# A decoder layer on eight cores: a copy of turned attention blocks moved ahead of the row maxima on VectorE, and value weights scaled by GpSimd

## The chip, the cores and the metric

One Trainium2 chip, eight cores. Each core runs the same program on its own sequence (batch of 8, one row of the batch per core); no data passes between cores. The time is the device time of the slowest core, in microseconds (us); the median of the runs is compared.

## What is computed

One pre-norm decoder layer, S = 256 tokens, D = 128 features, H = 16 heads of 8 features, all in float32:

```python
x = x + self_attention(layernorm(x))          # causal; softmax * resid_gain + skip_gain * eye - centre_gain * uniform
x = x + cross_attention(layernorm(x), ctx, ctx, mask)   # q, k, v from one KAN layer, rope on q and k
x = x + ffn(layernorm(x))                     # down(silu(gate(x)) * up(x)), int weights / 127

def kan_linear(x, base_w, spline_w, spline_scaler):
    base = silu(x) @ base_w.T
    bases = b_splines(x, grid)                # 8 cubic B-spline planes
    sw = spline_w * spline_scaler[..., None]
    return base + bases @ sw.T

scores = q @ k.T / sqrt(8) + mask; attention = softmax(scores); out = attention @ v
```

In the self attention each head's three gains multiply what comes of the values, so the kernel folds them into three copies of the value weights: `wv` (resid), `wv_centre`, `wv_skip`, each the 128x128 value weight with the 8 columns of a head multiplied by that head's gain.

## The kernel before, in words

Each engine has its instructions written out by hand in one order; semaphores tie them together, so an instruction that waits holds back all that stands behind it on its engine.

Attention works in units of one score bank (128 queries x 512 scores). A unit u goes through: scores on TensorE (`pe_scores`, two units at a time), the row maxima on VectorE (`dve_max`, L442 in the self attention, L475 in the cross attention, where the same instruction also adds the mask), the exponentials on ScalarE (`act_exp`, L335), four transposes of 128x128 on TensorE (`pe_turn`, L346) into one of two banks, a copy of the turned 128x512 block to SBUF (`act_copy`, L356, or `dve_copy`, L360), and the product with the values (`pe_values`, L375). The self attention has 12 units, the cross attention 16. Every odd unit of the cross attention is copied by VectorE, every even one by ScalarE. The two turn banks alternate, so `pe_turn(u)` waits for the copy of unit u-2. Score banks are four, so the scores of u wait for the exponentials of u-4.

In the cross attention TensorE's order is turn(0), turn(1), scores(4,5), turn(2), turn(3), scores(6,7), turn(4), turn(5), scores(8,9), values, and so on (L1019 to L1031): after each odd turn(u) come the scores of u+3 and u+4. VectorE's order (L1141 to L1146) is max(u), and behind it, for even u from 4 on, copy(u-3).

Value weights: VectorE multiplies them (`value_weights`, L1057 to L1063, called at L1099) after the two `queries_out` and ahead of the first four maxima of the self attention. They need the load of `attn_w`. TensorE's `values()` (L848) waits for them, then come the mean products (L857, L858, need the load of `uniform`), 12 warm-up matmuls that compute nothing (L958, `warm_up`, recorded at L183), turn(0), the extra products (L863, L864), and turn(1). ScalarE meanwhile goes from the keys (L719) through the spline steps of ctx (L510 to L528) to exponentials(0), waits for the mean products, copies values and means out (L724, L729), and does exponentials(1), a tanh (L504), exponentials(2), the copy of the extra products (L733), exponentials(3).

GpSimd casts two constants (`causal_b`, L681, is the last), and then scales the spline weights of the KAN layer: 24 multiplications of 128x384 (L686), 8 additions (L692), the base weights (L704 to L709), and at the end the weights of the output KAN layer, `kan_wo`: one of L711 and eight of L713. It starts when `scaler(1)` and the first half of the splines of ctx, `splines(1,0)`, have landed.

All loads are issued by SyncE into one queue, in this order: x, consts, causal, scaler(1), ctx_t, splines(1,0), attn_w, uniform, scaler(2), the other splines, base, scaler(0), rope, mask, out_w, ffn.

Layer norm 2 of the second token tile ends with L248 (`norm_xn`, both operands in SBUF, result in SBUF); behind it on VectorE stands L532 (`dve_silu` of ctx, again all in SBUF), for which TensorE's last products of ctx wait, and behind these stands the transpose of `norm_xn` on TensorE.

Of the kernel before, what the change touches and what calls it, by code (L numbers as in the profile page):

```python
# [16 lines left out]
CORES, S, D, H = 8, 256, 128, 16  # L17
P = 128
NT = S // P
HD = D // H  # L20
# [71 lines left out]
def build(nc, a, out):  # L92
    with ExitStack() as ctx:
        def sb(name, shape, dt=F32):
            return ctx.enter_context(nc.sbuf_tensor(name, shape, dt))

        def sem(name):
            return ctx.enter_context(nc.semaphore(name))
# [7 lines left out]
        banks = [ctx.enter_context(nc.psum_tensor(f"bank{n}", [P, 512], F32)) for n in range(8)]  # L106
# [20 lines left out]
        attn_w = sb("attn_w", [P, 2 * D + 3 * H])  # L127
        vw, w_proj = attn_w[:, 0:D], attn_w[:, D:2 * D]
        gains = attn_w[:, 2 * D:].rearrange("p (n h) -> p n h", n=3)
        uniform = sb("uniform", [P, NT, S])  # L130
        causal_f = sb("causal_f", [P, P])
        ctx_t = sb("ctx_t", [P, S])
# [14 lines left out]
        wv = sb("wv", [P, D])  # L147
        wv_centre = sb("wv_centre", [P, D])
        wv_skip = sb("wv_skip", [P, D])

        def kan_w(n, c):
# [6 lines left out]
        ld = {n: sem("ld_" + n) for n in ("x", "consts", "attn", "uniform", "causal", "ctx", "base",  # L158
                                          "rope", "mask_q", "out", "ffn")}
# [5 lines left out]
        small_w = sem("small_w")  # L165
# [14 lines left out]
        def warm_up(pe, n, bank):  # L180

            for _ in range(n):
                nc.tensor.matmul(bank[:], idle_in[:, 0:P], idle_in[:], start=True, stop=True, skip_group_check=True)  # L183
# [295 lines left out]
        class Splines:  # L479
# [83 lines left out]
            def pe_wait(self, pe, t, n):  # L563
# [3 lines left out]
                else:  # L567
# [8 lines left out]
        cross = CrossAttention("cross", [(t, 2 * pair + lane, part) for t in range(NT) for pair in range(2) for part in range(2) for lane in range(2)],  # L576
                               [0, 5, 1, 4] * 4, [6, 7] * 8, "AD" * 8, [3, 3], [2, 2])
# [46 lines left out]
        h = [spl[:, 2, t].rearrange("p (f q) -> p f q", f=FT) for t in range(NT)]  # L624
# [10 lines left out]
        with nc.Block() as block:  # L635
            @block.sync
            def _(sp):
                sp.dma_start(x_in[:], a["x"]).then_inc(ld["x"], 16)
                sp.dma_start(consts[:], a["consts"]).then_inc(ld["consts"], 16)
                sp.dma_start(causal_f[:], a["causal"]).then_inc(ld["causal"], 16)  # L640

                def load_scaler(r):
                    sp.dma_start(scaler[:, r], a["scaler"][:, r]).then_inc(ld_scaler[r], 16)

                def load_splines(r, c):
                    sp.dma_start(spl[:, r, c * 4:c * 4 + 4].rearrange("p c o -> p (c o)"), a["spline"][:, r, c]).then_inc(ld_spl[r][c], 16)

                load_scaler(1)
                sp.dma_start(ctx_t[:], a["ctx_t"]).then_inc(ld["ctx"], 16)
                load_splines(1, 0)  # L650
                sp.dma_start(attn_w[:], a["attn_w"]).then_inc(ld["attn"], 16)
                sp.dma_start(uniform[:].rearrange("p t q -> p (t q)"), a["uniform"]).then_inc(ld["uniform"], 16)
                load_scaler(2)
                load_splines(2, 0)
                load_splines(1, 1)
                load_splines(2, 1)
                sp.dma_start(base[:].rearrange("p r o -> p (r o)"), a["base"]).then_inc(ld["base"], 16)
                load_scaler(0)
                load_splines(0, 0)
                load_splines(0, 1)  # L660
                sp.dma_start(rope_c[:], a["rope"]).then_inc(ld["rope"], 16)
                sp.dma_start(mask_q[:].rearrange("p t k -> p (t k)"), a["mask_q"]).then_inc(ld["mask_q"], 16)
                sp.dma_start(out_w[:].rearrange("p c o -> p (c o)"), a["out_w"]).then_inc(ld["out"], 16)
                sp.dma_start(ffn_i[:].rearrange("p n f -> p (n f)"), a["ffn"]).then_inc(ld["ffn"], 16)
                for t in range(NT):
                    await_(sp, y_added, t)
                    sp.dma_start(out[t], x[:, t]).then_inc(stored.sem, 16)
                await_(sp, stored, NT - 1)

            @block.gpsimd  # L670
            def _(pool):

                for att in (self_att, cross):
                    nc.gpsimd.memset(att.v_aug[:], 0.0).then_inc(ones_set, 1)
                pool.wait_ge(ones_set, 2)
                for att in (self_att, cross):
                    nc.gpsimd.memset(att.v_aug[:, :, :, HD:HD + 1], 1.0).then_inc(ones_set, 1)
                pool.wait_ge(ld["consts"], 16)
                nc.gpsimd.tensor_copy(ident_b[:], ident)
                pool.wait_ge(ld["causal"], 16)  # L680
                nc.gpsimd.tensor_copy(causal_b[:], causal_f[:]).then_inc(cast, 1)  # L681

                def scale(r, c, dst, done):
                    pool.wait_ge(ld_scaler[r], 16)
                    pool.wait_ge(ld_spl[r][PLANE_ORDER.index(c) // 4], 16)
                    nc.gpsimd.tensor_tensor(dst, kan_w(r, c), scaler[:, r], ALU.mult).then_inc(done, 1)  # L686


                def sum_ctx(i, c):
                    pool.wait_ge(ctx_scaled, i + 1)  # L690
                    pool.wait_ge(ctx_v_scaled, i + 1)
                    nc.gpsimd.tensor_tensor(kan_w(1, c), kan_w(1, c), kan_w(2, c), ALU.add).then_inc(kan_w_ready[1], 1)  # L692

                for part in range(2):
                    planes = PLANE_ORDER[4 * part:4 * part + 4]
                    for c in planes:
                        scale(1, c, kan_w(1, c), ctx_scaled)
                    for n, c in enumerate(planes):
                        scale(2, c, kan_w(2, c), ctx_v_scaled)
                        if n:  # L700
                            sum_ctx(4 * part + n - 1, planes[n - 1])
                    sum_ctx(4 * part + 3, planes[3])
                pool.wait_ge(ld["base"], 16)
                nc.gpsimd.tensor_tensor(base[:, 1], base[:, 1], base[:, 2], ALU.add).then_inc(base_summed, 1)  # L704
                pool.wait_ge(base_summed, 1)
                nc.gpsimd.tensor_scalar(kan_w(1, NB), base[:, 1], 0.5, None, ALU.mult).then_inc(kan_w_ready[1], 1)
                for c in PLANE_ORDER:
                    scale(0, c, kan_w(0, c), kan_w_ready[0])
                nc.gpsimd.tensor_scalar(kan_w(0, NB), base[:, 0], 0.5, None, ALU.mult).then_inc(kan_w_ready[0], 1)  # L709
                pool.wait_ge(ld["out"], 16)  # L710
                nc.gpsimd.tensor_scalar(kan_wo[:, NB], out_w[:, NB], 0.5, None, ALU.mult).then_inc(out_w_ready, 1)  # L711
                for c in range(NB):
                    nc.gpsimd.tensor_tensor(kan_wo[:, c], out_w[:, c], out_w[:, KP], ALU.mult).then_inc(out_w_ready, 1)  # L713

            @block.scalar
            def _(act):
# [91 lines left out]
                v_to_sbuf()  # L808
                for u in range(1, 16):
                    cross.act_exp(act, u, -1.0)  # L810
                    if (u - 1) % 2 == 0:
                        cross.act_copy(act, u - 1)
                    if u == 11:
                        cross.act_values(act, 0)
# [25 lines left out]
            def _(pe):  # L840
# [114 lines left out]
                self_att.pe_scores(pe, (2, 3))  # L955
                values()
                mean_products()
                warm_up(pe, 12, banks[4])  # L958
                self_att.pe_turn(pe, 0)
                extras()  # L960
                await_(pe, ctx_kan.basis, 0)
# [57 lines left out]
                for u in range(16):  # L1019
# [4 lines left out]
                    if u in (5, 9, 13):  # L1024
                        n = (u - 5) // 4 * 2
# [28 lines left out]

            @block.vector
            def _(dve):
                def value_weights():  # L1057

                    dve.wait_ge(ld["attn"], 16)
                    for n, dst in ((0, wv[:]), (1, wv_centre[:]), (2, wv_skip[:])):  # L1060
                        last = nc.vector.tensor_tensor(dst.rearrange("p (h d) -> p h d", d=HD), vw.rearrange("p (h d) -> p h d", d=HD),
                                                       gains[:, n, :].unsqueeze(2).broadcast_to([P, H, HD]), ALU.mult)
                    last.then_inc(small_w, 1)  # L1063

                def queries_out(t):
                    dve.wait_ge(q_projected, 1)
                    nc.vector.scalar_tensor_tensor(out=self_att.qz[t][:], in0=q_bank[:, t * P:(t + 1) * P].unsqueeze(1).broadcast_to([P, HG, P]),
# [28 lines left out]
                dve.wait_ge(ld["consts"], 16)  # L1096
                queries_out(0)
                queries_out(1)
                value_weights()  # L1099
                for u in range(4):  # L1100
                    self_att.dve_max(dve, u)
                ctx_kan.dve_cubes(dve, 0, 0)
# [36 lines left out]
                for t in range(NT):  # L1139
                    cross_queries_out(t)  # L1140
                for u in range(16):  # L1141
                    cross.dve_max(dve, u)
                    if u >= 4 and u % 2 == 0:
                        cross.dve_copy(dve, u - 3)
                    if u == 14:
                        cross.dve_divide(dve, 0)  # L1146
                cross.dve_copy(dve, 13)
# [72 lines left out]
```

## Time and profile before

| | us |
|---|---|
| median of 3 runs | 122.91 (122.49 to 123.65) |
| the profiled execution, device time | 123.38 |
| its span on the slowest core (core 2) | 121.6 |
| spans of the eight cores | 117.3 to 121.6 |

The span runs from the first to the last instruction of a core; what lies around it is 1.8 us. The views below are of core 2 unless another core is named. PEclk or clock is the granted clock of TensorE as a share of 2.4 GHz.

### The profile page before, as it was taken

The page shows a single profiled execution, that of the slowest core. Times are in us where ns is not written, and L with a number is a line of the kernel's source. Part 1 is how long each engine was busy: PE and PEld are TensorE (multiplying, and loading weights), DVE is VectorE, ACT ScalarE, POOL GpSimd, SP SyncE. Part 2 cuts the span into 40 slices and gives each one's busy share as a digit, 9 for nine tenths or more (in the row PEclk, how much of TensorE's full clock was granted, in tenths as well). Part 3 has the DMA queues.
Part 4 walks back from the last instruction along what each step waited for, and adds up shares of the span by engine and source line. Part 5 has one row for each costly group of instructions (what it writes and reads, how often), then busy time and mean ns, then how long its engine had stood idle before and what let it go on. Part 6 is the DMA issues. An engine that isn't in the chain of part 4 may idle for free.

```text
span 121.6 us, 2529 instructions; the slowest of 8 cores (117.3 to 121.6 us)
## 1 busy us (share of the span) xinstructions
PE 103.5 (85%) x881; PEld 79.3 (65%) x882; DVE 78.1 (64%) x258; ACT 69.6 (57%) x173; POOL 40.9 (34%) x54
## 2 busy tenths in 40 slices
PE   6999299999999698899799977789698829989792
PEld 2356173877888498799799754466566528766491
DVE  1903993787678549895914664666669468687531
ACT  4019567429496989478000158656758898990130
POOL 7201999999999999400000000000000000000000
PEclk9999756999999999999999999999999975599999
DMA  3999999999500000000000000000000000000001
GB/s 99 140 241 312 330 337 311 320 315 332 210 14 0 0 0 5 0 0 0 5 0 0 0 0 0 0 5 3 0 5 0 0 3 5 0 0 0 0 0 43
DMA packets 3180, 9.23 MB, mean 76 GB/s; under 512 B 352, under 2 KB 1632, under 8 KB 3168
## 3 DMA queue, kind: packets, MB, share of 16 engines
q1 hardware_dynamic: 3168, 9.08, 25.1%
q8 instruction: 7, 0.11, 0.4%
q14 instruction: 5, 0.04, 0.1%
HBM read 8.94 MB, written 0.13 MB: 75 GB/s over the span
## 4 chain that ended last, share of the span: by engine, by line
PE 50%; DVE 21%; ACT 14%; DMA 7%; issue 4%; SPq 2%; DVEq 0%
PE bank L346 9%; PE bank L464 7%; DMA attn_w<-in_attn_w 7%; PE bank L885 6%; PE bank L890 4%; PE bank L432 3%; PE bank L375 3%; PE bank L183 3%; ACT ctx_kan_u L510 3%; DVE probs L360 2%; ACT ctx_kan_u L516 2%; DVE bank L475 2%; PE bank L387 2%; ACT ctx_kan_far L523 2%; PE bank L923 2%
## 5 line engine op out<-in xcount | busy, mean ns | idle before, releaser
L686 POOL TENSOR_TENSOR spl<-spl,scaler 128x384 f32<-128x384 f32 x24 | 23.5, 1009 | 5.8 <-DMA spl<-in_spline 5.7
L346 PE MATMUL bank<-consts,exps 128*128 128x128 f32 x112 | 17.4, 280 | 4.3 <-DVE probs L360 3.3
L475 DVE CUSTOM_DVE_ANT_0 bank<-bank,mask_q 128x256 f32<-128x256 f32 x32 | 12.9, 450 | 9.2 <-PE bank L464 9.2
L346 PEld LDWEIGHTS bank<-consts,exps 128*128 128x128 f32 x112 | 12.3, 140 | 9.1 <-issue 5.5
L335 ACT ACTIVATE exps<-bank,cross_row_max 128x256 f32<-128x256 f32 x32 | 13.1, 480 | 3.6 <-DVE cross_row_max L475 3.6
L360 DVE COPY probs<-bank 128x512 f32<-128x512 f32 x15 | 10.3, 688 | 5.7 <-PE bank L346 5.2
L335 ACT ACTIVATE exps<-bank,self_row_max 128x128 f32<-128x128 f32 (+1 forms) x32 | 11.0, 434 | 3.8 <-DVE self_row_max L442 3.8
L356 ACT ACTIVATE probs<-bank 128x512 f32<-128x512 f32 x13 | 7.8, 599 | 8.1 <-PE bank L346 7.9
L183 PE MATMUL bank<-idle_in 128*128 128x512 bf16 x27 | 10.5, 564 | 1.4 <-DVE idle_in L1093 1.2
L464 PE MATMUL bank<-cross_k,cross_qz 32*128 32x256 f32 x64 | 9.1, 400 | 0.0
L885 PE MATMUL bank<-ctx_kan_planes,spl 128*128 128x128 f32 x64 | 8.6, 278 | 0.4 <-issue 0.4
L885 PE MATMUL bank<-x_kan_planes,spl 128*128 128x128 f32 x64 | 7.7, 277 | 0.6 <-DVE x_kan_planes L560 0.6
L183 PEld LDWEIGHTS bank<-idle_in 128*128 128x128 bf16 x28 | 3.7, 137 | 7.0 <-issue 5.5
L885 PEld LDWEIGHTS bank<-ctx_kan_planes,spl 128*128 128x128 f32 x64 | 7.8, 191 | 0.7 <-issue 0.7
L923 PE MATMUL bank<-kan_wo,ctx_kan_planes 128*128 128x128 f32 x36 | 7.5, 354 | 0.6 <-DVE ctx_kan_planes L560 0.5
L692 POOL TENSOR_TENSOR spl<-spl 128x384 f32<-128x384 f32 x8 | 7.9, 1003 | 0.0
L885 PEld LDWEIGHTS bank<-x_kan_planes,spl 128*128 128x128 f32 x64 | 7.4, 192 | 0.8 <-DVE x_kan_planes L560 0.8
L923 PEld LDWEIGHTS bank<-kan_wo,ctx_kan_planes 128*128 128x128 f32 x36 | 6.9, 261 | 1.5 <-issue 0.9
L442 DVE TENSOR_REDUCE self_row_max<-bank 128x2 f32<-128x512 f32 (+1 forms) x12 | 7.6, 681 | 0.3 <-PE bank L432 0.3
L432 PE MATMUL bank<-self_k,self_qz 32*128 32x128 f32 (+1 forms) x64 | 6.8, 341 | 0.2 <-ACT self_k L719 0.2
L177 PE MATMUL bank<-causal_b,ident_b 128*128 128x512 bf16 x24 | 6.7, 395 | 0.0
L464 PEld LDWEIGHTS bank<-cross_k,cross_qz 32*128 32x128 f32 x64 | 5.5, 184 | 1.6 <-issue 0.7
(132 smaller groups left out, 194.0 us busy)
## 6 DMA issues: line engine op xcount, KB each, us to landing
spl<-in_spline SPq DMA_DIRECT2D x6, 768.0 KB, 12.0
out_w<-in_out_w SPq DMA_DIRECT2D x1, 640.0 KB, 20.1
scaler<-in_scaler SPq DMA_DIRECT2D x3, 192.0 KB, 8.2
base<-in_base SPq DMA_DIRECT2D x1, 576.0 KB, 13.6
rope_c<-in_rope SPq DMA_DIRECT2D x1, 576.0 KB, 19.2
ffn_i<-in_ffn SPq DMA_DIRECT2D x1, 576.0 KB, 20.9
uniform<-in_uniform SPq DMA_DIRECT2D x1, 256.0 KB, 8.8
mask_q<-in_mask_q SPq DMA_DIRECT2D x1, 256.0 KB, 19.2
```

The lines of the kernel that those rows point to most:

```text
L183: nc.tensor.matmul(bank[:], idle_in[:, 0:P], idle_in[:], start=True, stop=True, skip_group_check=True)
L335: last = nc.scalar.activation(exps[u % len(exps)][:, g * w:(g + 1) * w], bank[:, g * w:(g + 1) * w], ACT.Exp, bias=self.row_max[t][:, h:h ...
L346: last = nc.tensor.transpose(banks[self.turn_bank[u]][:, b * P:(b + 1) * P], exps[u % len(exps)][:, b * P:(b + 1) * P], ident)
L356: nc.scalar.activation(probs[u % len(probs)][:], banks[self.turn_bank[u]][:], ACT.Copy).then_inc(self.copied["A"], 1)
L360: nc.vector.tensor_copy(probs[u % len(probs)][:], banks[self.turn_bank[u]][:]).then_inc(self.copied["D"], 1)
L432: last = nc.tensor.matmul(o[:, g, :], self.qz[t][self.rows(lane), part * nh + g, :], self.k[self.rows(lane), 0:n_keys], start=False, stop= ...
L464: last = nc.tensor.matmul(banks[self.score_bank[u]][:, g * S:(g + 1) * S], self.qz[t][self.rows(lane), part * 2 + g, :], self.k[self.rows( ...
L475: last = nc.vector.tensor_tensor_reduce(o[:, g, :], o[:, g, :], mask_q[:, t], -1.0, LARGE, ALU.add, ALU.min, self.row_max[t][:, h:h + 1])
L686: nc.gpsimd.tensor_tensor(dst, kan_w(r, c), scaler[:, r], ALU.mult).then_inc(done, 1)
L692: nc.gpsimd.tensor_tensor(kan_w(1, c), kan_w(1, c), kan_w(2, c), ALU.add).then_inc(kan_w_ready[1], 1)
L885: last = nc.tensor.matmul(o[:, n * P:(n + 1) * P], kan_w(w, c)[:, n * D:(n + 1) * D], source.planes[t][:, c], start=(begin and n == 0), st ...
L923: last = nc.tensor.matmul(out_bank[t][:, 0:D], out_kan.planes[t][:, c], kan_wo[:, c, :], start=(i == 0), stop=(i == KP - 1), skip_group_ch ...
```

## The change

On SyncE, `ctx_t` and `attn_w` are issued ahead of `scaler(1)`; everything else keeps its order. The three multiplications for the value weights leave VectorE and stand on GpSimd, behind its cast of `causal_b` and ahead of its first scaling of spline weights. The warm-up matmuls ahead of turn(0) are 10 in place of 12. In the cross attention VectorE's copy(u-3) stands ahead of max(u), for u = 4, 6, ... 14. ScalarE's line is written in another way with the same meaning (`u % 2` for `(u - 1) % 2 == 0`).

```diff
@@ sync
                 sp.dma_start(causal_f[:], a["causal"]).then_inc(ld["causal"], 16)
+                sp.dma_start(ctx_t[:], a["ctx_t"]).then_inc(ld["ctx"], 16)
...
+                sp.dma_start(attn_w[:], a["attn_w"]).then_inc(ld["attn"], 16)
                 load_scaler(1)
-                sp.dma_start(ctx_t[:], a["ctx_t"]).then_inc(ld["ctx"], 16)
                 load_splines(1, 0)
-                sp.dma_start(attn_w[:], a["attn_w"]).then_inc(ld["attn"], 16)
@@ gpsimd
                 nc.gpsimd.tensor_copy(causal_b[:], causal_f[:]).then_inc(cast, 1)
+
+                pool.wait_ge(ld["attn"], 16)
+                for n, dst in ((0, wv[:]), (1, wv_centre[:]), (2, wv_skip[:])):
+                    last = nc.gpsimd.tensor_tensor(dst.rearrange("p (h d) -> p h d", d=HD), vw.rearrange("p (h d) -> p h d", d=HD),
+                                                   gains[:, n, :].unsqueeze(2).broadcast_to([P, H, HD]), ALU.mult)
+                last.then_inc(small_w, 1)
@@ scalar
-                    if (u - 1) % 2 == 0:
+                    if u % 2:
                         cross.act_copy(act, u - 1)
@@ tensor
-                warm_up(pe, 12, banks[4])
+                warm_up(pe, 10, banks[4])
@@ vector
-                value_weights()
...
                 for u in range(16):
-                    cross.dve_max(dve, u)
                     if u >= 4 and u % 2 == 0:
                         cross.dve_copy(dve, u - 3)
+                    cross.dve_max(dve, u)
                     if u == 14:
                         cross.dve_divide(dve, 0)
```

## Rows read from the trace of the kernel before

**Rows 1.** The page's first part: busy time, share of the span, instructions.

```profile
PE 103.5 (85%) x881; PEld 79.3 (65%) x882; DVE 78.1 (64%) x258; ACT 69.6 (57%) x173; POOL 40.9 (34%) x54
```

**Rows 2.** The view of the cores: span and mean granted clock.

```profile
core 2: 121.6 us, clock 0.944
...
core 4: 117.3 us, clock 0.971
```

**Rows 3.** The chain of waits, first 15 us: start, length, what.

```profile
3.51 8.55 DMA attn_w<-in_attn_w
...
13.93 1.01 DVE wv_skip L1061
```

**Rows 4.** Windows, TensorE: stretch, its length, PE busy (instructions), PEclk, DMA share, GB/s.

```profile
12.60:15.00 2.40, 0.01 (x1) 0.73 0.99 342
15.00:17.70 2.70, 2.49 (x8) 0.50 1.01 344
17.70:21.60 3.90, 3.89 (x13) 0.64 1.03 316
```

**Rows 5.** Timeline to 26 us: start, length, engine, line, instruction [idle before, releaser].

```profile
13.36 0.58 ACT L528 ACTIVATE bank<-ctx_kan_near 128x512 f32<-128x512 f32 x1
...
17.71 3.93 PE L183 MATMUL bank<-idle_in 128*128 128x512 bf16 x11 [0.22 <-issue]
...
23.27 1.14 ACT L335 ACTIVATE exps<-bank,self_row_max 128x128 f32<-128x128 f32 x4
...
25.90 1.28 DVE L442 TENSOR_REDUCE self_row_max<-bank 128x2 f32<-128x512 f32 x2
```

**Rows 6.** DMA issues: size, median us from issue to landing.

```profile
uniform<-in_uniform SPq DMA_DIRECT2D x1, 256.0 KB, 8.8
...
ctx_t<-in_ctx_t SPq DMA_DIRECT2D x1, 128.0 KB, 6.8
```

**Rows 7.** Timeline of GpSimd, its first scaling and its last instructions.

```profile
11.79 6.08 POOL L686 TENSOR_TENSOR spl<-spl,scaler 128x384 f32<-128x384 f32 x6 [5.67 <-DMA spl<-in_spline]
...
45.03 1.16 POOL L709 TENSOR_SCALAR base<-base 128x384 f32<-128x384 f32 x1
...
46.66 3.36 POOL L713 TENSOR_TENSOR kan_wo<-out_w 128x128 f32<-128x128 f32 x8
```

**Rows 8.** Who waited for whom: us in total, times, longest.

```profile
PE bank L346 <- DVE probs L360: 3.3, 4, 1.0
```

**Rows 9.** Timeline of one round of the cross attention (units 4 to 6).

```profile
77.93 0.43 DVE L475 CUSTOM_DVE_ANT_0 bank<-bank,mask_q 128x256 f32<-128x256 f32 x1 [1.09 <-PE bank L464]
...
78.66 0.69 DVE L360 COPY probs<-bank 128x512 f32<-128x512 f32 x1
...
79.49 0.63 PE L346 MATMUL bank<-consts,exps 128*128 128x128 f32 x4 [1.01 <-DVE probs L360]
```

**Rows 10.** Timeline, VectorE's instructions of layer norm 2 and first cross scores.

```profile
40.22 1.10 DVE L532 SCALAR_TENSOR_TENSOR ctx_kan_planes<-ctx_kan_planes,ctx_t 128x128 f32<-128x128 f32 x1
...
50.91 0.35 DVE L248 TENSOR_SCALAR norm_xn<-x_in,norm_v 128x128 f32<-128x128 f32 x1
51.17 0.29 DVE L532 SCALAR_TENSOR_TENSOR ctx_kan_planes<-ctx_kan_planes,ctx_t 128x128 f32<-128x128 f32 x1
...
67.54 1.13 PE L464 MATMUL bank<-cross_k,cross_qz 32*128 32x256 f32 x8
```

**Rows 11.** The same on core 3.

```profile
48.28 1.71 DVE L248 TENSOR_SCALAR norm_xn<-x_in,norm_v 128x128 f32<-128x128 f32 x1
49.91 0.28 DVE L532 SCALAR_TENSOR_TENSOR ctx_kan_planes<-ctx_kan_planes,ctx_t 128x128 f32<-128x128 f32 x1
...
50.24 0.71 PE L885 MATMUL bank<-ctx_kan_planes,base 128*128 128x128 f32 x4 [1.96 <-DVE ctx_kan_planes L532]
...
67.00 1.13 PE L464 MATMUL bank<-cross_k,cross_qz 32*128 32x256 f32 x8
```

**Rows 12.** GpSimd on core 3, its last eight instructions.

```profile
46.57 3.34 POOL L713 TENSOR_TENSOR kan_wo<-out_w 128x128 f32<-128x128 f32 x8
```

More of the change, by code:

```diff
@@ L1056, in _ @@
             def _(dve):
[L1057 to L1063, printed above, removed]
                 def queries_out(t):
```

## The prediction

> **What bounds the kernel now.** The page's first part comes first [rows 1]: TensorE is busy for 85% of the span, the others for 34 to 64%. The profile says that a busy TensorE is not one at its peak, so the next view is that of the cores [rows 2]: core 4 runs the same program 4.3 us faster than core 2, with a higher mean clock. The chain of waits shows where it begins [rows 3]: for the first 15 us the end hangs on one load, `attn_w` (3.51 to 12.06), then on VectorE's three multiplications, the last of which ends at 14.94. The windows show the price on TensorE [rows 4]: from 12.6 to 15.0 it does nothing, and its granted clock falls to 0.50 (1.2 GHz) and stays there for all the work up to about 20.5. So the wait is paid twice. On core 4 the wait is shorter and the clock doesn't fall there; that is nearly the whole difference of the spans.
>
> Second, the list of who waited for whom [rows 8]: TensorE's transposes wait four times for a copy by VectorE, 3.3 us in all. The timeline of one such round [rows 9] shows why: VectorE stands idle for 1.09 us until the scores of unit 6 are there, works its maxima, and only then copies unit 3, which had been turned before these scores began.
>
> **The load and the value weights.** `attn_w` moves from the seventh to the fifth load. What lies ahead of it in the queue then is x, consts, causal and `ctx_t` (128 KB), in place of also `scaler(1)` (192 KB) and the splines (768 KB). `ctx_t`, with 192 KB of scaler ahead, landed at 2.56 + 6.8 = 9.4 us [rows 6]; `attn_w` (152 KB, with 128 KB ahead) should be there no later. GpSimd's multiplication has no row with a broadcast operand. From below: the 128x128 ones of `kan_wo`, 3.36 / 8 = 0.42 us; from above 1.01 us, the 128x384 ones (6.08 / 6) [rows 7]. I take 0.42 because the size is equal: done by 10.7; at 1.01 it would be 12.4. Both are before TensorE asks for them at 12.6 [rows 4], and GpSimd had nothing to do up to 11.79 [rows 7]. Behind its three instructions stands its whole scaling stream, which waits for the splines anyway; these now land where `attn_w` did, about 12.1, so the stream moves by 0.3 us. `uniform`, with the same bytes ahead of it, lands at 12.8 as before [rows 6].
>
> GpSimd is the slower engine for such work by the Trainium skill ("GPSIMD Engine Reference", Engine selection: about twice VectorE's time with two inputs). VectorE took 0.85 to 1.01 us here, so by that rule an estimate of some 2 us each, done at 15.4, which would leave the wait on TensorE where it is (the third rival); the sum goes by the rows.
>
> **The head.** TensorE goes on at 12.6 without a gap, so I take the clock as staying up. Values and means took 2.5 us at half clock [rows 4], now 1.25: 13.85. A warm-up costs 0.43 at half clock (11 recorded ones took 3.93, with the clock coming back at the end [rows 5]), 0.21 at full: ten take 2.15, to 16.0. From there to turn(2) the chain is at full clock already in the trace, 21.65 to 25.1, so 3.45: turn(2) ends at 19.4. ScalarE beside it: its spline squares end at 13.94 [rows 5]; four groups of exponentials at 1.14 and four short instructions of about 0.3 end at 19.7, which holds turn(3) back by some tenths but not max(4): VectorE copies unit 2 at 19.4 and starts max(4) at 20.0. Before it started at 25.90 [rows 5]. Gain in the head 5.9 us. VectorE's own relief (2.9 us less work) is in this: the maxima 0 to 3 are done by 13.9 and the spline basis of ctx by 15.9, before turn(1) asks for it.
>
> **What the head's gain meets.** Everything but GpSimd and the loads moves by 5.9 us. GpSimd's stream stays, with its end at 50.02 + 0.3. Its weights are still in time (the last of ctx, due at 37.8 in place of 43.7, is ready at 37.6). But VectorE's `norm_xn` of tile 1 falls from 50.91 to 45.0, into GpSimd's L709 and `kan_wo` [rows 7, 10]. The rows show what that costs: without GpSimd L248 took 0.35 and L532 0.29; beside it L532 took 1.10 [rows 10]. In the trace's times, plus 0.3: L248 waits from 45.0 for the end of the instruction before L709 (45.3), L532 for the end of L709 (46.5) and ends at 46.75, in place of 51.46 - 5.9 = 45.55. Price 1.2. TensorE waits for L532, so its gap of 0.6 us there becomes 1.8. On core 3, where this gap was 1.96 us [rows 11], the clock fell afterwards: from the end of L532 to the first cross scores it took 67.00 - 50.19 = 16.81 us, on core 2 67.54 - 51.46 = 16.08 [rows 10, 11]. Of 0 or 0.73 I take 0.7, since the slowest of eight cores counts. So 5.9 - 1.2 - 0.7 = 4.0 is left at the first cross scores.
>
> How long VectorE can be held is open. On core 3 L248 took 1.71 us, from 48.28 to 49.99, and GpSimd's eight instructions of 0.42 ended at 49.91 [rows 11, 12]: it was held for several of them. The Trainium skill ("SBUF — State Buffer", Who interferes with whom) has an exclusive lock, held for one instruction, for which the other engine waits. By that rule L248 would have waited at most 0.42 there; this trace doesn't agree with it for short instructions one behind another. By the rule the price is bounded at about 1.2; by the row it can reach until GpSimd is done (a rival below).
>
> **The cross attention.** Copy(u-3) needs turn(u-3), which stands ahead of scores(u, u+1) on TensorE, so the copy fits into VectorE's idle 1.09 us (0.69 with its overlap, 0.6 net [rows 9]) and max(u) starts no later. TensorE's turn(3), turn(5), turn(9) and turn(13) lose 1.01, 1.01, 1.01 and 0.29 us [rows 8, 9]. What is late next: a round without values is then 1.2 us of turns and 1.1 of scores, 2.3, on TensorE; VectorE has four maxima of 0.38 and a copy of 0.6, 2.1, and ScalarE four exponentials of 0.39 and a copy of 0.5, 2.1. So TensorE is the bound, with little to spare: following the times from scores(4,5) on, exponentials(5) come out level with turn(5). The rounds with values (1.0 us more) restore the slack. Gain 3.3; if VectorE were late by its copy each time, 3.3 - 4 x 0.5 = 1.3. I take 3.3. The tail from unit 14 on follows ScalarE's copy and keeps its length. ScalarE's rewritten line changes nothing.
>
> **Sum**, against the profiled execution's 123.38: head -5.9, GpSimd in VectorE's way +1.2, clock +0.7, cross -3.3, together -7.3: 116.1, span 114.3. The median before stands 0.5 below the profiled one: 115.6 us.
>
> **The rivals.**
> All of it counts (0.10): L248 and L532 find gaps and the clock stays. For it: core 4's span. Against: every L532 that met 1-us instructions took about 1.1. 122.91 - 9.2 = 113.7.
> VectorE held until GpSimd is done (0.13), as on core 3: L532 then ends near 50.7 in place of 46.75. 115.6 + 3.9 = 119.5. Against: it happened only beside the 0.42-us instructions, and VectorE is due before these.
> The head gives nothing (0.06): `attn_w` lands as late as before, or GpSimd takes twice VectorE's 0.85 to 1.01 us for each multiplication, and TensorE's gap and slow clock stay; only the cross attention's 3.3 stays: 119.6.
> The copy order does nothing (0.03), as VectorE or ScalarE is late in its turn: 115.6 + 3.3 = 118.9.
> Slower than before (0.03): GpSimd's multiplication is expensive in rows of 8 with a broadcast factor. It stands in front of both TensorE's `values()` and GpSimd's stream. With a load at 9.4 and T each, the head's gain is gone when 9.4 + 3T reaches 14.94 + 0.85 (two fewer warm-ups), T = 2.1, and the cross attention's 3.3 too at T = 3.2: from there on slower. At T = 4, ten times the `kan_wo` rows: values at 21.4, head +5.6, VectorE held at norm 2 some 1.3, cross -3.3: 126.5.
>
> **How the numbers follow.** My forecast has 0.65: 115.6. Its own range is 114.6 to 117.2. To hold 8 in 10 the range takes in the first rival and half of those near 119: 113.6 to 119.0. This measurement tells about 1% from no change. All cases but the last, and a mishap of two together, are faster by over 1%: 0.94, same 0.03, slower 0.03.
>
> **What would show it.** Right: TensorE's idle time before `values()` (2.4) is gone and its granted clock 1.00 up to 40 us; max(4) near 20; L532 of ctx tile 1 near 46.7, about 1 us long, and TensorE's gap before it 1.8; the row "PE bank L346 <- DVE probs" near zero; first cross scores to the end 54.1 - 3.3 = 50.8 us. Wrong: a wait of TensorE for GpSimd's `wv_skip`; L248 or L532 over 2 us; maxima of the cross attention that start later than the end of their scores; ScalarE's exponentials as the releaser of every turn.

## The result and the profile after

The changed kernel takes 119.85 us (median of 4 runs, 119.0 to 123.24); the kernel before took 123.03 beside it (4 runs, 122.49 to 123.65). The ratio is 0.9717, 95% interval 0.9639 to 0.9795: 2.8% faster. It leaves out the run of 123.24, in which two cores of one die were granted a clock of 0.83 and 0.84 on average, against 0.94 and more on the others. The forecast was 115.6, and its range ended at 119.0.

The page's first part and its row of the granted clock:

```profile
PE 100.3 (85%) x880; PEld 79.0 (67%) x880; DVE 79.9 (68%) x255; ACT 68.8 (58%) x173; POOL 41.8 (35%) x57
...
PEclk9999999999999999755999999999999985999999
```

Beside [rows 1], VectorE has three instructions fewer and is yet busy for 1.8 us more: something holds it. The clock of this core is full until some 47 us and then falls to about half.

The view of the cores:

```profile
core 0: 118.2 us, clock 0.957
...
core 6: 114.0 us, clock 0.970
core 7: 117.6 us, clock 0.942
```

The slowest core now needs 118.2 us, against 121.6 [rows 2]. Core 6 is 3.6 us ahead of core 7, the next to it in this list, and the others lie between 116.2 and 117.3; what it does otherwise is the clue to the whole case.

**The head.** The timeline of core 0, start, length, engine, line, instruction:

```profile
7.07 0.41 POOL L685 TENSOR_TENSOR wv<-attn_w 128x128 f32<-128x128 f32 x1 [1.92 <-DMA attn_w<-in_attn_w]
...
11.42 0.71 PE L857 MATMUL bank<-wv,norm_xt 128*128 128x128 f32 x4
...
12.81 2.32 PE L183 MATMUL bank<-idle_in 128*128 128x512 bf16 x10
...
19.38 1.28 DVE L442 TENSOR_REDUCE self_row_max<-bank 128x2 f32<-128x512 f32 x2
```

`attn_w` is there at 7.07, GpSimd takes 0.41 us for a multiplication, TensorE goes on without a gap, its ten warm-ups take 2.32 us at full clock, and max(4) starts at 19.38 in place of 25.90 [rows 3 to 5]. On all eight cores it starts between 19.3 and 20.0.

**Layer norm 2.** The same view where the two instructions are that the prediction asked about:

```profile
33.03 1.96 POOL L698 TENSOR_TENSOR spl<-spl 128x384 f32<-128x384 f32 x2
33.16 2.87 DVE L248 TENSOR_SCALAR norm_xn<-x_in,norm_v 128x128 f32<-128x128 f32 x1
34.94 1.00 POOL L710 TENSOR_TENSOR base<-base 128x384 f32<-128x384 f32 x1
35.95 0.28 DVE L532 SCALAR_TENSOR_TENSOR ctx_kan_planes<-ctx_kan_planes,ctx_t 128x128 f32<-128x128 f32 x1
36.03 1.23 POOL L712 TENSOR_SCALAR base<-base 128x384 f32<-128x384 f32 x1
...
46.56 3.33 POOL L719 TENSOR_TENSOR kan_wo<-out_w 128x128 f32<-128x128 f32 x8
46.62 3.35 DVE L248 TENSOR_SCALAR norm_xn<-x_in,norm_v 128x128 f32<-128x128 f32 x1
49.90 0.28 DVE L532 SCALAR_TENSOR_TENSOR ctx_kan_planes<-ctx_kan_planes,ctx_t 128x128 f32<-128x128 f32 x1
...
50.23 1.23 PE L891 MATMUL bank<-ctx_kan_planes,base 128*128 128x128 f32 x4 [3.59 <-DVE ctx_kan_planes L532]
```

An instruction of 0.35 us alone [rows 10] takes 2.87 us in tile 0 and 3.35 in tile 1. Both times it ends where GpSimd makes its first pause: in tile 0 after two L698 and one L710 (34.94 + 1.00; L712 starts 0.09 later), in tile 1 after all eight of `kan_wo` (46.56 + 3.33). It was not one GpSimd instruction that VectorE waited for but three, and then eight. TensorE stands for 3.59 us.

On core 6:

```profile
46.11 3.40 POOL L719 TENSOR_TENSOR kan_wo<-out_w 128x128 f32<-128x128 f32 x8
46.20 0.45 DVE L248 TENSOR_SCALAR norm_xn<-x_in,norm_v 128x128 f32<-128x128 f32 x1
46.56 0.56 DVE L532 SCALAR_TENSOR_TENSOR ctx_kan_planes<-ctx_kan_planes,ctx_t 128x128 f32<-128x128 f32 x1
...
47.17 0.71 PE L891 MATMUL bank<-ctx_kan_planes,base 128*128 128x128 f32 x4 [0.97 <-DVE ctx_kan_planes L532]
```

The same two instructions, in the same place of the same run, are let in. This is the only core on which tile 1 isn't held (on the others L248 takes 1.79 to 3.35 us). Windows behind it, for core 0 and then core 6: busy time of PE, PEld, DVE, ACT, POOL, the granted clock, the share of the DMA engines and GB/s:

```profile
46.00:55.00 9.00, 5.41 (x28) 5.22 (x27) 7.84 (x17) 3.20 (x8) 3.89 (x10) 0.67 0.00 0
...
46.00:55.00 9.00, 7.39 (x64) 7.01 (x64) 7.53 (x22) 4.85 (x11) 3.50 (x9) 1.00 0.00 0
```

In these nine us core 0 has 28 matmuls recorded where core 6 has 64, partly for the wait, partly because the clock falls behind it (0.67 against 1.00).

These two cores are the only ones on which the clock stays up behind tile 0. The same view for an earlier stretch, core 0 and then core 2:

```profile
35.00:44.00 9.00, 6.53 (x54) 6.18 (x55) 5.30 (x15) 6.96 (x16) 8.91 (x10) 1.00 0.01 2
...
35.00:44.00 9.00, 6.92 (x35) 6.63 (x36) 4.00 (x7) 5.38 (x14) 8.91 (x10) 0.62 0.01 2
```

On core 2 it falls to a mean of 0.62 behind tile 0's hold, on cores 1, 3, 4, 5 and 7 to 0.62 to 0.81. The length of TensorE's wait alone doesn't decide it: it waited 2.38 us for tile 0 on core 0 and 2.14 on core 2. Where the clock fell there, tile 1 comes later: its L248 starts 27.5 to 28.8 us behind max(4), against 26.9 on core 6 and 27.2 on core 0.

**The cross attention.** Two groups of the page: busy us, mean ns, idle before:

```profile
L346 PE MATMUL bank<-consts,exps 128*128 128x128 f32 x112 | 17.0, 280 | 1.5 <-ACT exps L335 1.4
...
L475 DVE CUSTOM_DVE_ANT_0 bank<-bank,mask_q 128x256 f32<-128x256 f32 x32 | 12.6, 454 | 3.1 <-PE bank L464 3.1
```

TensorE's wait for VectorE's copies (3.3 us, [rows 8]) is gone. The first cross scores start at 68.03 on core 0, and from there to the end it is 118.2 - 68.03 = 50.2 us (121.6 - 67.54 = 54.1 before [rows 10]): 3.9 less.

So the slowest core gained 6.5 us in the head and 3.9 in the cross attention, 10.4 in all, and its span is 3.4 shorter. Seven us were lost between max(4) and the first cross scores. That stretch, worked out core by core from the timelines (start of max(4), start of the first scores), is what the experiments are about:

| core | before | after |
|---|---|---|
| 0 | 26.12, 67.54: 41.42 | 19.38, 68.03: 48.65 |
| 1 | 25.03, 66.46: 41.43 | 19.82, 67.24: 47.42 |
| 2 | 25.90, 67.54: 41.64 | 19.85, 66.47: 46.62 |
| 3 | 23.48, 67.00: 43.52 | 19.43, 66.30: 46.87 |
| 4 | 21.28, 63.23: 41.95 | 19.97, 66.67: 46.70 |
| 5 | 25.22, 66.72: 41.50 | 19.72, 66.17: 46.45 |
| 6 | 23.64, 67.26: 43.62 | 19.28, 63.20: 43.92 |
| 7 | 23.24, 65.64: 42.40 | 19.84, 67.36: 47.52 |

Before, it is 41.4 to 42.0 us, except on the three cores on which L248 of tile 1 took 1.09 to 1.81 us (3, 6, 7: 42.4 to 43.6). After, it is 46.5 to 48.7, and on core 6, where only tile 0 is held, 43.9.

### The profile page after: what moved, and what is told of

It reads as the page before. It is cut to its first block, busy times and chain, and to the rows that moved or that the text cites. A ratio compares the mean times of both kernels' runs of the same rounds, so it can differ in the third digit from the quotient of the medians.

```text
span 118.2 us, 2526 instructions; the slowest of 8 cores (114.0 to 118.2 us)
## 1 busy us (share of the span) xinstructions
PE 100.3 (85%) x880; PEld 79.0 (67%) x880; DVE 79.9 (68%) x255; ACT 68.8 (58%) x173; POOL 41.8 (35%) x57
## 2 busy tenths in 40 slices
DMA packets 3180, 9.23 MB, mean 78 GB/s; under 512 B 352, under 2 KB 1632, under 8 KB 3168
## 4 chain that ended last, share of the span: by engine, by line
PE 58%; DVE 18%; ACT 16%; issue 5%; ACTq 0%; DVEq 0%
PE bank L891 10%; PE bank L346 7%; PE bank L896 7%; PE bank L183 6%; PE bank L432 5%; DVE norm_xn L248 5%; PE bank L464 5%; ACT exps L335 4%; PE bank L375 3%; ACT ctx_kan_u L510 2%; PE bank L387 2%; PE bank L929 2%; ACT ctx_kan_u L516 2%; PE bank L940 2%; DVE ctx_kan_planes L560 2%
## 5 line engine op out<-in xcount | busy, mean ns | idle before, releaser
L256 ACT ACTIVATE norm_xt<-bank 128x128 f32<-128x128 f32 x4 | 1.1, 278 | 13.3 <-PE bank L252 13.3
L183 PE MATMUL bank<-idle_in 128*128 128x512 bf16 x26 | 7.8, 459 | 1.2 <-DVE idle_in L1091 1.2
L929 PE MATMUL bank<-kan_wo,ctx_kan_planes 128*128 128x128 f32 x36 | 6.7, 322 | 1.5 <-DVE ctx_kan_planes L560 1.5
L698 POOL TENSOR_TENSOR spl<-spl 128x384 f32<-128x384 f32 x8 | 7.9, 1002 | 0.0
L929 PEld LDWEIGHTS bank<-kan_wo,ctx_kan_planes 128*128 128x128 f32 x36 | 6.0, 231 | 2.8 <-issue 2.1
L248 DVE TENSOR_SCALAR norm_xn<-x_in,norm_v 128x128 f32<-128x128 f32 x6 | 7.4, 1262 | 0.1
L748 ACT ACTIVATE cross_k<-bank 128x128 f32<-128x128 f32 x2 | 0.6, 278 | 10.7 <-PE bank L922 10.7
```

What stands on the lines that cost most here:

```text
L248: nc.vector.tensor_scalar(self.xn[t][:], x[:, t], mean, r2, ALU.subtract, ALU.mult).then_inc(self.normed.sem, 1)
L929: last = nc.tensor.matmul(out_bank[t][:, 0:D], out_kan.planes[t][:, c], kan_wo[:, c, :], start=(i == 0), stop=(i == KP - 1), skip_group_ch ...
```

## The experiments

**The two halves alone.** Theory A: the head's gain is given back at layer norm 2, and what is left is the cross attention's. Theory B: it is the other way round. `e1_cross_only` is the kernel before with this edit; `e2_head_only` is the changed kernel with the reverse of it:

```
                 for u in range(16):
-                    cross.dve_max(dve, u)
                     if u >= 4 and u % 2 == 0:
                         cross.dve_copy(dve, u - 3)
+                    cross.dve_max(dve, u)
```

> The kernel before with the copy ahead of the maxima alone. Theory A (the head's gain is given back at layer norm 2, where VectorE's norm_xn is held by GpSimd, and what is left of the change is the cross attention): 123.0 - 3.5 = 119.5 us, as fast as the whole change; from the first cross scores to the end 50.2 to 50.8 us instead of 54.1; the four waits of TensorE for VectorE's copies gone. Rival B (the cross attention gives little alone, the head carries the gain): 122 us or more.

> The change without the copy's new place. Theory A: 122.5 to 123.2 us, the same as before within 0.5; max(4) at 19.3 to 20.0, norm_xn of both tiles 2 to 3.4 us long, first cross scores at 66.2 to 68.0 as in the whole change. Rival B: 119 to 120 us.

Cross alone: 119.17 us, ratio 0.9686 (0.9623 to 0.9749). Head alone: 122.94, ratio 0.9978 (0.9938 to 1.0017). The cross attention gives all that the change gives (its cores are held at times as well: on core 0 L248 of tile 1 took 3.33 us beside the run of `kan_wo`); the head, with its 6 us in the trace, gives nothing. Theory B falls. Inside the run of the head alone, tile 1 was let in on cores 3, 6 and 7 (L248 0.44 to 0.46 us): spans of 117.4, 116.6 and 117.1. The five others, held for 1.80 to 3.33 us, have 119.7 to 121.4. In the kernel before, seven of the eight cores had 119.8 to 121.6. So most of the head's gain is there on the cores where tile 1 isn't held, and none or little of it on the others.

**What kind of a hold.** Theory A1: VectorE's form of instruction (one input tensor, two numbers per row) is what can't get in beside GpSimd's two-input ones, since L532 with two inputs was let in [rows 10]. Theory A2: GpSimd's instructions, one right behind another, leave no opening, whatever VectorE asks. `e3_two_inputs` gives VectorE's instruction two inputs; `e4_pool_waits` puts waits that are already fulfilled ahead of each of GpSimd's eight (the signals behind the instructions are left out here):

```
-  nc.vector.tensor_scalar(self.xn[t][:], x[:, t], mean, r2, ALU.subtract, ALU.mult)
+  nc.vector.scalar_tensor_tensor(out=self.xn[t][:], in0=x[:, t], scalar=mean,
+      in1=r2.broadcast_to([P, D]), op0=ALU.subtract, op1=ALU.mult)
```

```
+  pool.wait_ge(ld_scaler[0], 16)
+  pool.wait_ge(ld_spl[0][1], 16)
   nc.gpsimd.tensor_tensor(kan_wo...)
```

> The whole change, and norm_xn of layer norm 2 written with a second tensor operand (r2 broadcast) instead of two scalars. Theory A1 (it is the form with two scalars, one tensor in, one out, all in SBUF, that is kept out for as long as GpSimd has no pause; an instruction with two tensors in SBUF gets in at the next end of a GpSimd instruction, as L532 did with 1.10 and 0.56): norm_xn of tile 0 at most 1.2 us and of tile 1 at most 1.2, L532 behind it 0.5 to 1.1; time 117.0 us. Rival A2 (it is GpSimd's run of instructions that lets nobody in, whatever VectorE's form): norm_xn stays at 2 to 3.4 us, 119.8 us.

> The whole change, and two waits that are long fulfilled ahead of each of GpSimd's eight kan_wo instructions, as its scaling instructions have them, in whose runs norm_xn got in after 0.5 to 1.0 us. Theory A2: norm_xn of tile 1 falls to 0.4 to 0.8 us, tile 0 stays at 2 to 2.9; 118.5 us. Theory A1: nothing changes, tile 1 stays at 1.8 to 3.4 us; 119.8.

Two inputs: 119.53, ratio 0.9737 (0.9632 to 0.9842). Tile 0 was held for 1.65 to 4.21 us, tile 1 on four of the eight cores (1.86 to 2.07 us), where A1 had at most 1.2. A1 falls. Fulfilled waits: 119.71, ratio 0.9739 (0.9692 to 0.9786), no better than the change itself, tile 1 again held on four cores. So A2's opening isn't made by a wait that costs nothing. But this run shows what is at stake, since its cores fall in two groups. The cores:

```profile
core 0: 112.4 us, clock 1.000
core 1: 116.6 us, clock 0.956
core 2: 113.1 us, clock 0.985
core 3: 117.7 us, clock 0.955
```

and tile 1 on core 0, then on core 3, in the timeline:

```profile
45.29 3.40 POOL L721 TENSOR_TENSOR kan_wo<-out_w 128x128 f32<-128x128 f32 x8
45.38 0.45 DVE L248 TENSOR_SCALAR norm_xn<-x_in,norm_v 128x128 f32<-128x128 f32 x1
...
47.26 3.35 POOL L721 TENSOR_TENSOR kan_wo<-out_w 128x128 f32<-128x128 f32 x8
48.49 2.19 DVE L248 TENSOR_SCALAR norm_xn<-x_in,norm_v 128x128 f32<-128x128 f32 x1
```

Cores 4 to 7 repeat this in turn (112.8, 116.7, 113.1, 117.3). Whoever is let in has a span of 112.4 to 113.1, lower than the forecast's 114.3; whoever is held, 116.6 to 117.7. The slowest core sets the time, so four lucky cores are worth nothing.

Tile 1's hold is not the whole difference, though. From max(4) to L248 of tile 1 the four cores that are let in take 25.9 to 26.6 us, the four others 28.0 to 29.1: on average 2.5 of the 3.7 us by which their stretches differ have been lost before tile 1 is due. On these four TensorE's clock has a mean of 0.62 to 0.81 between 35 and 44 us, on the four that are let in 1.00. The pattern is the same in the five traces that have the early head and L248's work on VectorE (the whole change, `e2_head_only`, `e3_two_inputs`, `e4_pool_waits`, `e8_values_on_vector`), 40 cores in all. On the 17 whose clock stays at 1.00 in this stretch tile 1's step starts 0.06 to 0.11 us behind the first of GpSimd's eight instructions; 12 are let in and 5 held. On the 23 whose clock falls it starts 0.8 to 1.7 us into the run; 2 are let in and 21 held. In every one of the 40, tile 0's hold ended with the same pause of GpSimd, 0.08 to 0.10 us long, which puts VectorE in step with GpSimd's stream, so that tile 1 meets the run of `kan_wo`; a fall of the clock brings it in deeper.

**Out of GpSimd's way.** `e5_norm_on_scalar` gives L248's work to ScalarE (VectorE only makes the 128x1 shift), `e6_kan_wo_later` lets GpSimd start `kan_wo` only when the second silu product (L532) is done, `e7_scalar_and_later` does both:

```
+  nc.vector.tensor_scalar(self.shift[t][:], r2, mean, -1.0, ALU.mult, ALU.mult)
...
+  def act_xn(self, act, t):
+      nc.scalar.activation(self.xn[t][:], x[:, t], ACT.Identity,
+          bias=self.shift[t][:], scale=self.v[t][:, 14:15])
```

```
   pool.wait_ge(ld["out"], 16)
+  await_(pool, ctx_kan.silu, 1)
   ... kan_wo
```

> The whole change, and the last step of layer norm 2 done by ScalarE (r2 * x - mean * r2, with one more small VectorE instruction for the shift). Theory A (GpSimd's hold on VectorE's norm_xn took the head's gain): TensorE's transpose of tile 0 about 2.5 us earlier (33.9 instead of 36.1), norm 2 of tile 1 ready near 44.3. What is left to be held is the silu product of ctx (two tensors in SBUF), which TensorE's last ctx products need: let in at the end of a 1-us instruction 116.5 us, held until GpSimd is done 119. Rival C (the middle is bound by something else, GpSimd's weights or ScalarE): 119.8 us and no earlier first cross scores.

> The whole change, and GpSimd starts the nine kan_wo instructions only when VectorE's silu product of ctx tile 1 is done. Theory A: norm_xn of tile 0 is held as before (2 to 3 us), that of tile 1 takes 0.35 us and the product behind it 0.29; the latter ends near 47.2 instead of 50.2, TensorE's gap before it about 0.7 us, no fall of the clock there; first cross scores at 63.3; 116.5 us. Rival C: 119.8 us.

> Both of the two before: layer norm 2's last step on ScalarE and kan_wo after the silu product. Theory A: the product of ctx tile 1 ends at 45.0 to 46.1, first cross scores at 61 to 62, first cross scores to the end 50.3 to 50.8 as in the whole change; 114.0 us. Rival C: as either of the two alone, 116.5 or more.

ScalarE alone: 118.72 (five executions, 114.31 to 119.39). In the fastest of the five all eight cores had spans of 111.8 to 112.5, so the spread is between executions with and without held cores. Now L532 is the first of VectorE's to meet the run: held for 2.33 to 3.55 us on cores 1, 3 and 6 (spans 116.2 to 116.9), 0.28 to 0.65 on the others (112.1 to 114.1). The hold has moved to the next instruction. `kan_wo` later: 117.48, ratio 0.9555 (0.9479 to 0.963). L248 of tile 1 is 0.34 to 0.35 on all eight cores, while tile 0 is still held for 1.65 to 3.93, and the spans are 113.0 to 116.6. Both: 115.83 (115.7 to 115.94), ratio 0.9408 (0.9348 to 0.9469), faster than both kernels. Its timeline on core 0:

```profile
33.22 1.38 DVE L542 SCALAR_TENSOR_TENSOR ctx_kan_planes<-ctx_kan_planes,ctx_t 128x128 f32<-128x128 f32 x1
33.34 0.49 ACT L262 ACTIVATE norm_xn<-x_in,norm_shift,norm_v 128x128 f32<-128x128 f32 x1 [0.53 <-DVE norm_shift L252]
...
45.19 0.28 DVE L542 SCALAR_TENSOR_TENSOR ctx_kan_planes<-ctx_kan_planes,ctx_t 128x128 f32<-128x128 f32 x1
45.31 0.49 ACT L262 ACTIVATE norm_xn<-x_in,norm_shift,norm_v 128x128 f32<-128x128 f32 x1 [1.27 <-DVE norm_shift L252]
45.63 0.53 POOL L728 TENSOR_SCALAR kan_wo<-out_w 128x128 f32<-128x128 f32 x1 [1.09 <-DVE ctx_kan_planes L542]
```

ScalarE's 0.49 us isn't touched by GpSimd's run beside it, in which VectorE's product is held (1.38, no longer on the path). In tile 1 GpSimd waits 1.09 us for VectorE, which costs nothing, since `kan_wo` isn't due before the output. Seven cores have spans of 111.8 to 112.5; core 2, with 113.9, had its clock fall to a mean of 0.92 between 20 and 40 us, and sets the time. Expected was 114.0; of the 1.8 us more, the 1.4 between core 2 and the next core are that clock's. Its cause is open: TensorE's waits in front of it (0.25 us for tile 0's `norm_xn`, 1.64 for `o_lane`) are the same as on core 0 (0.26 and 1.64), where it stayed up.

**Was the move to GpSimd needed?** `e8_values_on_vector` keeps the new order of the loads, but puts the three multiplications back on VectorE, behind `queries_out(1)`:

```
-  nc.gpsimd.tensor_tensor(dst...)   (three)
...
   queries_out(1)
+  value_weights()
```

> The whole change, but the value weights are multiplied by VectorE again, behind the two queries_out; the loads keep the new order. Theory D (the earlier load of attn_w is what opened the head, and GpSimd's part in it is worth little): attn_w is there at 7.1, VectorE multiplies from 9.2 in 0.3 us each, as GpSimd has not begun its stream, values() on TensorE starts at 11.4 to 12.2 without a gap; 119.9 us like the whole change. Rival E (the move to GpSimd is needed): TensorE waits for wv_skip over 1 us, clock falls, max(4) over 21.

119.96 us, the fastest execution 119.53 (the changed kernel 119.85, the fastest 119.0). VectorE takes 0.28 us for each multiplication on core 0 (starts at 9.23, 9.43, 9.63), where GpSimd takes 0.41, and max(4) starts at 19.51. The earlier load opened the head; the move to GpSimd is worth nothing. (`e8_values_on_vector` keeps the ten warm-ups. What two fewer of them give wasn't run by itself; at 2.32 / 10 each it is an estimate of 0.5 us.)

The move even costs something later. VectorE's copy behind the addition to `x_in`, on core 0 of the changed kernel and then of this one:

```profile
30.27 0.69 DVE L360 COPY probs<-bank 128x512 f32<-128x512 f32 x1 [0.91 <-DVE x_in L1071]
...
29.98 0.69 DVE L360 COPY probs<-bank 128x512 f32<-128x512 f32 x1 [0.50 <-DVE x_in L1066]
```

VectorE stands for 0.91 us in the one and 0.50 in the other, though TensorE's work in front of it is the same, and L248 of tile 0 starts 13.78 and 13.36 us behind max(4). This is so on all eight cores: about 0.4 us more in every kernel that multiplies the value weights on GpSimd, and not in the others. Why isn't shown. In the kernel before the same multiplications took 0.85 to 1.01 us on the path [rows 3], beside GpSimd's stream.

**Does the head pay once nothing is held?** The two edits of `e7_scalar_and_later` on the kernel with the cross order only, and on the kernel before:

> The kernel before with the cross order of the change and the two edits of e7_scalar_and_later (the last step of layer norm 2 on ScalarE, the kan_wo multiplications held until the second silu product), and without the change's head. Theory H: the head's some 6 us were there all the time and were lost only in the hold of layer norm 2; with the hold gone they count, and this kernel, which lacks them, runs some 4 to 6 us behind e7_scalar_and_later (115.8): 120 to 122, with the first cross scores at 66 to 68. Theory M: the stretch between self attention and cross attention has some slack of its own (on core 4 of the kernel before, nothing was held and the first cross scores started at 63.2, on core 6 with the early head and the hold of tile 0 alone at the same 63.2; in e7 they start at 61.4 to 62.0), so that only some 1.5 us of the head's gain arrive: 117 to 118, first cross scores at 63 to 64.

> The kernel before with the two edits of e7_scalar_and_later alone, no part of the change. By either theory it is the run above plus what the cross order is worth, 3.3 to 3.9 us: theory M 120.5 to 121.5 (cores 0, 2 and 3 of the kernel before had their first cross scores at 67.0 to 67.5, and would now have them at 63 to 64), theory H 123 to 125. If the cross order were worth less where cross attention starts earlier, this run would lie closer to the run above than 3 us.

On the cross order: 118.7, ratio 0.9728 (0.9638 to 0.9817). On the kernel before: 122.91, ratio 0.9978 (0.9926 to 1.0029). With nothing held, the stretch from max(4) to the first cross scores hardly varies:

| kernel | max(4) starts, eight cores | the stretch |
|---|---|---|
| `e10_recipe_on_before` | 21.48 to 25.00 | 41.81 to 41.84 |
| `e9_recipe_on_cross` | 21.16 to 24.15 | 41.81 to 41.83 |
| `e7_scalar_and_later` | 19.15 to 19.89 | 42.23 to 42.26, core 2: 43.62 |

The first two rows have sixteen cores within 0.03 us, so the middle is a chain with no slack, and but for these 0.4 us what the head gains passes through whole, as theory H had it; theory M's slack isn't there. (The third row is 0.4 longer. It is VectorE's later copy, as just shown, since here the value weights are GpSimd's again, and it is there already at ScalarE's `norm_xn` of tile 0, 13.6 us behind max(4) in the first two rows and 14.0 in the third. Core 2's 1.4 on top are its clock's.) The times came out between the two theories, which the head's size can explain: 120 to 122 was reckoned from a max(4) of some 26, as in [rows 5], and here the latest was 24.15. Against `e7_scalar_and_later` the ratio differs by 0.032, which is 3.9 us of 122.9 (2.9 by the medians); at max(4) the slowest cores differ by 24.15 - 19.89 = 4.3. The cross order is worth 0.025 here, 3.1 us. It also shows why the two edits give the kernel before nothing: in that kernel the cores with a late head (0, 1, 2, 5) weren't held, and the held ones (3, 6, 7) had an earlier head; both reached the cross attention at 65.6 to 67.5.

## Why the prediction was wrong

- The load, the value weights and the head: nearly as forecast. GpSimd's multiplication is 0.41 (0.42 taken), no gap, clock at 1.00, max(4) at 19.3 to 20.0 (20.0). The load came 2.3 us sooner than its bound, which changed nothing. From the slowest core before (2) to the slowest after (0) the gain is 25.90 - 19.38 = 6.5; 5.9 was said. But the start was read on core 2, nearly the latest: over the eight cores max(4) stood anywhere from 21.28 to 26.12. Other kernels with the head of before had their latest at 23.83 (`e1_cross_only`), 24.15 and 25.00, so a head at 19.9 is worth 3.9 to 6.2.
- The cross attention: -3.3 was said, 3.9 in the trace and 3.9 for `e1_cross_only` by its ratio (0.031 x 122.9). Right, slightly small.
- **What the head's gain meets** is the step that failed. It said that L248 of tile 1 waits for the end of one GpSimd instruction, price 1.2, and priced tile 0 at nothing, taking it to move with the rest. Core 2 before and core 0 after, compared: from max(4) to L248 of tile 1, 25.01 us and 27.24, so 2.2 are lost there, 0.4 of them ahead of tile 0 (VectorE's later copy) and 1.8 by tile 0's hold; from there to the end of L532, 0.55 and 3.56, so tile 1's hold costs 3.0. The two holds together cost 4.8 in place of 1.2. Core 6 shows tile 0's part with next to nothing of tile 1's: its stretch is 43.92, 2.0 to 2.5 more than the 41.4 to 42.0 of the cores before that weren't held, of which VectorE's later copy is 0.4. On the cores whose clock fell behind tile 0 more is lost ahead of tile 1 (up to 28.80 on core 3, 3.8 over core 2 before), and less in its hold.
- The clock: 0.7 was said. From the end of L532 to the first cross scores core 0 takes 68.03 - 50.18 = 17.85, against 16.08 on core 2 before: 1.8. The gap in front of it is 3.59 us; behind the 1.96 of core 3 before [rows 11] the fall cost 0.7. The length of the gap doesn't settle it: on cores 2, 3 and 5 after, with gaps of 1.63, 1.86 and 2.58 us, it is 16.08 and the clock stayed. That the clock would also fall behind tile 0, as on six cores, was no term of the sum. On core 6 (0.97, clock 1.00) it takes 63.20 - 47.12 = 16.08, as if nothing had happened.

The sum with the measured terms: head -6.5, VectorE's later copy +0.4, GpSimd in VectorE's way +4.8, clock +1.8, cross -3.9, together -3.4: 121.6 - 3.4 = 118.2, the span.

The second rival ("VectorE held until GpSimd is done", 119.5) is near what happened, 119.85, with L532 of tile 1 ending at 50.18 (50.7 there). That its time fits so well is in part luck: it had all 5.1 us of the hold in tile 1, where 3.0 were lost, and head and cross attention gained 1.2 more than it had while the clock cost 1.1 more. It had 0.13, on the ground that this had happened only beside the 0.42-us instructions and that VectorE would be due ahead of them. Both grounds failed for one reason: tile 0 was held too, beside instructions of 0.96 to 1.0 us, and the 2.2 us lost up to there brought tile 1 into the run of `kan_wo` (at 46.62, with 45.0 forecast). The evidence was in the trace before: two cores on which L248 took 1.71 and 1.81 us beside that run. It was weighed as an exception, against many VectorE instructions that lost one GpSimd instruction each.

By the rule of the Trainium skill ("SBUF — State Buffer", Who interferes with whom) the lock is held for one instruction. From that follows, as an estimate, a wait of at most the length of one, here 1.0 and 0.42 us. The runs don't agree with that bound: 2.87 and 3.35 us. They agree where VectorE got in at the next end (L532 at 1.10 [rows 10]).

**What stays open.** Why VectorE is let in on some cores and held on others at the same place isn't settled. At the start of the run the time doesn't tell them apart (0.09 us behind it on core 6, let in; 0.06 on core 0, held); deeper in it nearly all are held. The form of VectorE's instruction and a fulfilled wait on GpSimd make no difference. What GpSimd works seems to matter: in the four traces with the late head, beside its scaling multiplications of 128x384 (L686 of the kernel before), none of these VectorE instructions took more than 1.11 us, while tile 0 in the eight others fell beside the stretch with the additions (L698 of the changed kernel) and L710, and was held up to the pause behind it every time. What makes the difference isn't shown. Every hold of over 1.2 us in the twelve traces ends with GpSimd's first pause or the end of its run; a wait that truly stops GpSimd (`e6_kan_wo_later`) removes it in tile 1.

## What to carry to other kernels

Before a gain early in a kernel is counted, follow it to the next place where an engine whose stream does not move with it (here GpSimd, fed by the loads) shares time with the path, and price both tiles there, not only the last one, and the clock behind each. Where several cores run the same program, a step that takes 0.35 us on one and 1.7 on another is an experiment already made: take the slow value as the forecast where the slowest core counts. GpSimd's work that isn't urgent is best put behind a wait for VectorE's urgent step, and a short step between two waits is safer on ScalarE, which wasn't held.

## What the runs showed of the hardware

- VectorE's instruction of 0.35 us took up to 3.35 us beside eight GpSimd instructions of 0.42 us, and up to 3.93 beside ones of 1.0 us (`e6_kan_wo_later`; 4.21 in the form with two inputs); holds this long ended with GpSimd's first pause, even one of 0.09 us.
- Two waits that are already fulfilled between GpSimd's instructions don't let VectorE in; the run of eight took 3.34 to 3.42 us with them and 3.33 to 3.40 without (the changed kernel).
- ScalarE's activation over the same 128x128 took 0.49 us in the middle of such a run in which VectorE's product was held for 1.38.
- The granted clock fell behind a gap of TensorE of 3.59 us on core 0 (mean 0.67 over the nine us around it, 46 to 55), which cost 1.8 us by the first cross scores, and not behind one of 0.97 on core 6 (1.00). It fell behind 2.14 us on core 2 (0.62 from 35 to 44) and stayed up behind 2.38 on core 0 (1.00).
- With three instructions fewer on VectorE the same copy started 0.4 us later, on all eight cores of every such kernel; the cause is open.
